# Delta-rule layer with quantised FFN on 8 cores: half of two gate blocks moved into the first delta rule, more store buffers for the quantised weights, next tile transposed on TensorE

## What was changed

- The quantised w_gate and w_up go out through six buffers, not four; two of the six lie over the junk output of ScalarE's sums. The last of the 16 units is clipped on VectorE instead of being signed on ScalarE. The first three halves of W_down are read for their sums as soon as their places in SBUF are free.
- The last two halves in the kept places (12 and 15) stay in SBUF and are quantised first, so 14 halves are read again and not 16. Signs of halves run two ahead of the GELUs.
- The next tile's normalised rows are transposed on TensorE after gate blocks 13 and 14 and taken by VectorE, not by DMA. The layer norm sits ahead of GELU 2 on ScalarE, not 3, and its power on GpSimd ahead of the load of gate block 4, not 9.
- The first 16 of the 32 matmuls of gate blocks 0 and 1 of the first tile are made in the last eight pairs of the first delta rule, four behind each pair, into two banks that these pairs leave free.

```diff
-    "wq_out": (4, 16),
+    "wq_out": (6, 16), "wq_d": (1, 1),
-    qo = [at(f"qo{i}", 136 + 4 * i, 4096, F8) for i in range(4)]
+    qo = [at(f"qo{i}", k0, 4096, F8) for i, k0 in enumerate((136, 140, 144, 148, 160, 164))]
-    units = [... for u in ((5, 6, 0, 1, 2, 3, 4, 7) if wi == 1 else WORD)]
+    units = [... for u in ((5, 6, 0, 4, 1, 2, 3, 7) if wi == 1 else WORD)]
...
         for g, (wi, key, u) in enumerate(units):
-            w.wait_ge(*s["wq_q"].at(g))
+            w.wait_ge(*s["wq_q"].at(g) if g < 15 else s["wq_d"].at())
...
+            if (wi, u) == (1, 0):
+                sp_d_sum(e, w, 0)
+            if (wi, u) == (1, 4):
+                sp_d_sum(e, w, 1)
+                sp_d_sum(e, w, 2)
...
         for wi in range(2):
+            if wi:
+                for g in (4, 5):
+                    w.wait_ge(*s["wq_out"].at(g))
...
-            for g in range(8 * wi, 8 * wi + 8):
+            for g in range(8 * wi, 8 * wi + 8 - wi):
                 w.wait_ge(*s["wq_mag"].at(g))
-                if g >= 4:
-                    w.wait_ge(*s["wq_out"].at(g - 4))
+                if g >= NQ:
+                    w.wait_ge(*s["wq_out"].at(g - NQ))
...
+        e.tensor_scalar(wt[:, :], wt[:, :], MAGIC, 1.0, ALU.subtract, ALU.min)
+        e.drain()
+        w.wait_ge(*s["wq_out"].at(15 - NQ))
+        e.tensor_scalar(qo[15 % NQ][:, :], wt[:, :], -1.0, None, ALU.max, saturate=False).then_inc(*s["wq_d"].mark())
...
-    DS_ACT = {9: 6, 16: 8, 23: 10, 30: 12, 37: 14}
-    DS_DVE = {12: 7, 19: 9, 26: 11, 33: 13, 39: 15}
+    DS_ACT = {9: 6, 16: 8, 23: 10, 33: 13, 36: 14}
+    DS_DVE = {12: 7, 19: 9, 26: 11, 30: 12, 39: 15}
...
-        for h in range(NH - 4, NH):
+        for h in (NH - 3, NH - 2):
             w.wait_ge(*s["ds_a" if h in DS_ACT.values() else "ds_v"].at(h))
...
+    KEPT = (12, 15)
+
+    def d_half(i):
+        return KEPT[i] if i < 2 else (i - 2 if i < 14 else i - 1)
+
+    def d_buf(i):
+        return dsb[KEPT[i] % 4] if i < 2 else dqb[(i - 2) % 4]
...
-            if h == H1_AT:
-                sp_h(e, w, 1)
...
-        if (key, u) == ("f1", 9):
+        if (key, u) == ("f1", 9 if it else 4):
             pool_ln(e, w, it + 1)
...
+    def gate_bank(it, m):
+        return f"D{(m if it else m + 2) % 4}"
+
+    HEAD_AT = 36
+
+    def pe_gate_head(e, w, n):
+
+        for j in range(4 * (n - HEAD_AT), 4 * (n - HEAD_AT) + 4):
+            m, k = divmod(j, 16)
+            b = gate_bank(0, m)
+            sl = ring_get(w, 0, "f1", m)
+            if k == 0:
+                bank_free(w, b)
+            if k == 8:
+                for o in range(8):
+                    w.wait_ge(*s["fs"].at(0, o))
+            e.matmul(ps[b][:, :], chunk(sl, k), gate_part(0, k), start=(k == 0), stop=False)
...
         for m in range(16):
-            b = f"D{m % 4}"
+            b = gate_bank(it, m)
             sl = ring_get(w, it, "f1", m)
-            bank_free(w, b)
+            head = it == 0 and m < 2
+            if not head:
+                bank_free(w, b)
             ring_last(it, "f1", m, b)
-            for k in range(32):
+            for k in range(16 if head else 0, 32):
...
+            if it == 0 and m in (13, 14):
+                pe_h(e, w, 1, 2 * m - 26)
+                pe_h(e, w, 1, 2 * m - 25)
...
                     pe_step(e, w, *steps[2 * n])
                     pe_step(e, w, *steps[2 * n + 1])
+                    if n >= HEAD_AT:
+                        pe_gate_head(e, w, n)
...
             if it == 0:
-                for h in range(3):
-                    dve_d_mag(e, w, h)
+                for i in range(2):
+                    dve_d_mag(e, w, i)
...
+                for c in range(NC):
+                    dve_h(e, w, 1, c)
...
+            if it == 0:
+                for i in range(2):
+                    act_d_sign(e, w, i)
             for m in range(16):
-                if m == (9 if it else 3) and front and back:
+                if m == (9 if it else 2) and front and back:
                     act_ln(e, w, t)
                 if back:
                     act_gelu(e, w, it, m)
-                if it == 0:
-                    act_d_sign(e, w, m)
+                if it == 0 and m < NH - 2:
+                    act_d_sign(e, w, m + 2)
```

More of the change, by code:

```diff
@@ L93 @@
     "const": (1, 16), "constg": (2, 16), "pre_pe": (1, 1), "pre_dve": (1, 1), "pre_act": (1, 1), "pre_dma": (1, 1),
-    "cast": (2, 16), "back": (6, 16), "wq_in": (8, 16), "wq_out": (4, 16), "wq_absA": (1, 1), "wq_mag": (1, 1), "wq_q": (1, 1),
+    "cast": (2, 16), "back": (6, 16), "wq_in": (8, 16), "wq_out": (6, 16), "wq_d": (1, 1), "wq_absA": (1, 1), "wq_mag": (1, 1), "wq_q": (1, 1),
     "ds_in": (4, 16), "ds_v": (1, 1), "ds_a": (1, 1), "ds_sum": (1, 1), "ds_sc": (1, 1), "onesd": (1, 16),
@@ L281, in program @@
     WORD = (0, 1, 2, 3, 6, 7, 4, 5)
-    units = [(wi, key, u) for wi, key in enumerate("gu") for u in ((5, 6, 0, 1, 2, 3, 4, 7) if wi == 1 else WORD)]
+    units = [(wi, key, u) for wi, key in enumerate("gu") for u in ((5, 6, 0, 4, 1, 2, 3, 7) if wi == 1 else WORD)]
     EARLY = (4, 7, 10, 13, 15, 6, 9, 12)
@@ L297, in pool_cast @@
         e.dma_start(slot(s_w[key], u), slot(w_hbm[key], u)).then_inc(*s["cast"].mark(i, slot=i % 2))
+    NQ = len(qo)
     N_CONST = len(CONSTS) + 11
@@ L358, in sp_pre @@
         for g, (wi, key, u) in enumerate(units):
-            w.wait_ge(*s["wq_q"].at(g))
-            e.dma_start(slot(s_w[key], u), qo[g % 4][:, :]).then_inc(*s["wq_out"].mark(g, slot=g % 4))
+            w.wait_ge(*s["wq_q"].at(g) if g < 15 else s["wq_d"].at())
+            e.dma_start(slot(s_w[key], u), qo[g % NQ][:, :]).then_inc(*s["wq_out"].mark(g, slot=g % NQ))
+            if (wi, u) == (1, 0):
[3 more added lines that the diff above has]
+                sp_d_sum(e, w, 2)
     def act_pre(e, w):
@@ L372, in act_pre @@
             e.drain().then_inc(*s["wq_absA"].mark(wi))
-            for g in range(8 * wi, 8 * wi + 8):
+            for g in range(8 * wi, 8 * wi + 8 - wi):
                 w.wait_ge(*s["wq_mag"].at(g))
-                if g >= 4:
-                    w.wait_ge(*s["wq_out"].at(g - 4))
-                e.activation(qo[g % 4][:, :], wsl[units[g][2]][:, :], AF.Sign, bias=epsb[:, 3:4], scale=1.0,
+                if g >= NQ:
+                    w.wait_ge(*s["wq_out"].at(g - NQ))
+                e.activation(qo[g % NQ][:, :], wsl[units[g][2]][:, :], AF.Sign, bias=epsb[:, 3:4], scale=1.0,
                              saturate=False).then_inc(*s["wq_q"].mark(g))
@@ L489, in program @@
     NH = 16
-    H1_AT = 7
-    DS_ACT = {9: 6, 16: 8, 23: 10, 30: 12, 37: 14}
-    DS_DVE = {12: 7, 19: 9, 26: 11, 33: 13, 39: 15}
+    DS_ACT = {9: 6, 16: 8, 23: 10, 33: 13, 36: 14}
+    DS_DVE = {12: 7, 19: 9, 26: 11, 30: 12, 39: 15}
     def sp_back(e, w, i):
@@ L505, in sp_d_sums, with sp_d_sum @@
             sp_back(e, w, i)
-        for h in range(NH):
+        for h in range(3, NH):
             if h in (4, 5, 6):
                 sp_back(e, w, h - 1)
[L509 to L512, removed]
-        for h in range(NH - 4, NH):
-            w.wait_ge(*s["ds_a" if h in DS_ACT.values() else "ds_v"].at(h))
+            sp_d_sum(e, w, h)
+        for h in (NH - 3, NH - 2):
+            w.wait_ge(*s["ds_a" if h in DS_ACT.values() else "ds_v"].at(h))
+    def sp_d_sum(e, w, h):
+        if h >= 4:
+            w.wait_ge(*s["ds_a" if h - 4 in DS_ACT.values() else "ds_v"].at(h - 4))
+        e.dma_start(dsb[h % 4][:, :], slot(w_hbm["d"], h // 2, 2048, h % 2 * 2048)
+                    ).then_inc(*s["ds_in"].mark(h, slot=h % 4))
     def dve_d_sum(e, w, h):
@@ L554, in dve_d_spread, with sp_d_in @@
         e.drain()
+    KEPT = (12, 15)
[3 more added lines that the diff above has]
+        return dsb[KEPT[i] % 4] if i < 2 else dqb[(i - 2) % 4]
+    def sp_d_in(e, w, i):
+        h = d_half(i)
+        e.dma_start(dqb[(i - 2) % 4][:, :], slot(w_hbm["d"], h // 2, 2048, h % 2 * 2048)
+                    ).then_inc(*s["dq_in"].mark(i, slot=(i - 2) % 4))
     def sp_d_quant(e, w):
@@ L560, in sp_d_quant, with dve_d_mag, act_d_sign @@
         w.wait_ge(*s["fl"].at(0, NC - 1))
-        for h in range(NH + 4):
-            if h == H1_AT:
-                sp_h(e, w, 1)
[L564 to L582, removed]
+        for i in (2, 3, 4):
+            sp_d_in(e, w, i)
+        for i in range(NH):
+            h = d_half(i)
+            w.wait_ge(*s["dq_q"].at(i))
+            e.dma_start(slot(s_w["d"], h // 2, 2048, h % 2 * 2048), dqo[i % 4][:, :]
+                        ).then_inc(*s["dq_out"].mark(i, slot=i % 4))
+            if 1 <= i < NH - 4:
+                sp_d_in(e, w, i + 4)
+    def dve_d_mag(e, w, i):
+        if i >= 2:
+            w.wait_ge(*s["dq_in"].at(i))
+        e.tensor_scalar(d_buf(i)[:, :], d_buf(i)[:, :], ffsc[:, 4:5], MAGIC, ALU.mult, ALU.add
+                        ).then_inc(*s["dq_mag"].mark(i))
+    def act_d_sign(e, w, i):
+        w.wait_ge(*s["dq_mag"].at(i))
+        if i >= 4:
```

(24 more changed lines are left out.)

## The computation

```python
h = layernorm(x)                                   # 16 x 2048 x 1024
q, k, v = silu(conv(h @ W_q)), silu(conv(h @ W_k)), silu(conv(h @ W_v))
beta = sigmoid(h @ W_b)
delta_out = delta_rule_chunkwise(q, k, v, beta)
fir_s, fir_l = conv(v, fir_short_w), conv(v, fir_long_w)
gate_in = concat([h, fir_s, fir_l, delta_out])     # 4096 wide
hid = gelu(gate_in @ W_fuse1 + b_fuse1)            # 2048 wide
logits = (hid @ W_fuse2 + b_fuse2).reshape(b, l, H, 4)
...                                                # the four streams mixed by them, rmsnorm
x = x + o @ W_o

def weight_quant(w):
    scale = 1.0 / clip(mean(abs(w)), 1e-5)
    return clip(round(w * scale), -1, 1) / scale
gate = silu(act_quant(y) @ weight_quant(w_gate).T) # y = layernorm(x)
up = act_quant(y) @ weight_quant(w_up).T
x = x + act_quant(gate * up) @ weight_quant(w_down).T
```

## Baseline

| | before |
|---|---|
| time, median of 3 runs | 3869.3 us (3863.37 to 4194.83) |
| profiled execution, its time | 3862.29 us |
| its span, slowest core | 3860.7 us (cores 3845.5 to 3860.7) |
| TensorE busy | 3420.4 us, 89% |
| VectorE / ScalarE busy | 46% / 42% |
| DMA | mean 142 GB/s over the span, 141 of it HBM |
| granted TensorE clock | 0.957 to 0.980 by core |

### Its profile

How to read it: one execution, slowest core, us unless ns; L and a number is a source line. 1 busy time by engine, 2 the same in 40 slices (tenths; PEclk the granted TensorE clock), 3 DMA queues, 4 the chain that set the end, 5 groups by cost and what they waited for, 6 DMA issues and landing times.

```text
span 3860.7 us, 63248 instructions; the slowest of 8 cores (3845.5 to 3860.7 us)
## 1 busy us (share of the span) xinstructions
PE 3420.4 (89%) x21175; PEld 1719.7 (45%) x21175; DVE 1787.4 (46%) x3780; ACT 1610.8 (42%) x2865; POOL 368.1 (10%) x559
## 2 busy tenths in 40 slices
PE   1056798999999999999999999999999999999799
PEld 0023444554445444544445444544445444544344
DVE  5525416661365406661366406661366407651343
ACT  3445436451364316451364316441464317541222
POOL 0100002000110002000110002000110002000100
PEclk9988899999999999999999999999999999999899
DMA  7898995845541565245531565145531565145224
GB/s 239 238 236 160 220 283 123 164 101 185 165 114 50 128 218 138 63 92 182 166 113 50 137 209 143 58 99 180 161 113 50 142 211 142 53 105 180 77 68 108
DMA packets 306016, 546.99 MB, mean 142 GB/s; under 512 B 224489, under 2 KB 224651, under 8 KB 273642
## 3 DMA queue, kind: packets, MB, share of 16 engines
q0 software_dynamic: 62384, 343.25, 31.1%
q1 hardware_dynamic: 242170, 182.92, 18.3%
q10 hardware_dynamic: 1152, 16.78, 1.5%
HBM read 487.12 MB, written 57.93 MB: 141 GB/s over the span
## 4 chain that ended last, share of the span: by engine, by line
PE 65%; DVE 11%; DVEq 6%; DMA 6%; issue 5%; ACT 4%; ACTq 2%; POOL 0%; SPq 0%; POOLq 0%
PE psD L1385 22%; PE psD L1626 14%; PE psD L1814 6%; PE psD L856 5%; PE psX L1830 3%; PE psY L1830 3%; DVE z L1699 2%; PE psD L885 2%; DMA wsl<-w_u 1%; DMA wsl<-w_g 1%; DMA s_wq<-ring 1%; DVEq L1288 1%; PE psX L1139 1%; PE psY L246 1%; DVE S_f L1291 1%
## 5 line engine op out<-in xcount | busy, mean ns | idle before, releaser
L1626 PE MATMUL psD<-ringq,yqf 128*128 128x512 fp8e4 x3984 | 971.7, 380 | 33.5 <-ACT tslc L1677 20.7
L1626 PEld LDWEIGHTS psD<-ringq,yqf 128*128 128x128 bf16 x3984 | 371.7, 98 | 379.8 <-issue 64.4
L1385 PE MATMUL psD<-ff,ring 128*128 128x512 bf16 x2048 | 463.1, 379 | 0.0
L856 PE MATMUL psD<-h,ring 128*128 128x512 bf16 x1536 | 363.1, 387 | 25.1 <-DMA ring<-w_v 21.6
L1397 ACT ACTIVATE hid<-psD,b1b 128x512 bf16<-128x512 f32 x128 | 87.9, 686 | 678.5 <-PE psD L1385 678.4
L1385 PEld LDWEIGHTS psD<-ff,ring 128*128 128x128 bf16 x2048 | 200.5, 98 | 242.1 <-issue 0.8
L1699 DVE SCALAR_TENSOR_TENSOR z<-psD,ystat,tslc 128x512 bf16<-128x512 f32 x256 | 191.8, 749 | 158.3 <-PE psD L1626 92.2
L1677 ACT ACTIVATE tslc<-psD,ystat 128x512 bf16<-128x512 f32 x256 | 175.6, 686 | 188.7 <-PE psD L1626 155.9
L1385 PE MATMUL psD<-h,ring 128*128 128x512 bf16 x1024 | 244.9, 382 | 0.6 <-DVE do_feat L264 0.6
L1385 PE MATMUL psD<-do_feat,ring 128*128 128x512 bf16 x1024 | 241.9, 379 | 0.0
L856 PEld LDWEIGHTS psD<-h,ring 128*128 128x128 bf16 x1536 | 143.0, 99 | 216.9 <-issue 70.4
(11 more groups left out here) (324 smaller groups left out, 5226.1 us busy)
## 6 DMA issues: line engine op xcount, KB each, us to landing
ring<-s_wf POOLq DMA_DIRECT2D x120, 1024.0 KB, 7.1
x<-x SPq DMA_DIRECT2D x16, 2048.0 KB, 12.1
ringq<-s_wg POOLq DMA_DIRECT2D x64, 512.0 KB, 3.7
ringq<-s_wu POOLq DMA_DIRECT2D x64, 512.0 KB, 3.6
ringq<-s_wd POOLq DMA_DIRECT2D x64, 512.0 KB, 4.0
wsl<-w_g SPq DMA_DIRECT2D x8, 2048.0 KB, 31.2
wsl<-w_u ACTq DMA_DIRECT2D x8, 2048.0 KB, 32.0
dsb<-w_d SPq DMA_DIRECT2D x16, 1024.0 KB, 24.4
```

What stands on the lines that cost most here:

```text
L856: i = e.matmul(ps[b][:, :], sl[:, k * 512 + (m % 4) * 128:k * 512 + (m % 4) * 128 + 128], h[:, k * 512:(k + 1) * 512], start=(k == 0), sto ...
L1385: i = e.matmul(ps[b][:, :], chunk(sl, k), part(k), start=(k == 0), stop=(k == 31))
L1626: i = e.matmul(ps[b][:, :], yqf[it % 2][:, k * 512 + t2 * 128:k * 512 + t2 * 128 + 128], sl[:, k * 512:(k + 1) * 512], start=(k == 0), sto ...
```

## Forecast, written ahead of the run

Bounds taken: weight quantising and stores, then DMA queues, an engine chain in the delta rule, TensorE in the gate. Terms -15, +4 and -7 were summed as -18 to -25 us: likeliest 3846 against 3869 us, range 3826 to 3864.

## On the chip

The edit hardly moved the run time (-0.28%).

| | before | changed |
|---|---|---|
| time, median of 14 runs | 3866.7 us | 3856.7 us |
| ratio, 95% interval | | 0.9972 [0.9962, 0.9982] |
| profiled execution, its time | 3862.3 us | 3858.0 us |
| its span, slowest core | 3860.7 us | 3856.4 us |

The kernel became 0.28% faster, about 11 us. The forecast was 3846 us with a range of 3826 to 3864: the time lies inside, at about half of the forecast gain. The two profiled executions lie nearer to each other (4.3 us) than the medians (10 us): executions of the changed kernel other than the profiled one took as little as 3849.6 us. In some executions the cores of one die show a lower granted clock and take longer; the ratios leave these out, and where a profiled execution was one of them, its stages are read from the other die.

The account below looks back on a forecast made before the run.

Parts of the forecast that it names:

- -15 us for the gate: First gate: GELU stop, moved matmuls, signs and TensorE transposes together were to change the time by about -15 us.
- +4 for the delta rule: First delta rule: 32 inserted gate matmuls cannot all fit into TensorE's idle time, lengthening the chain by 4 us.
- -7 for the first stage: Before the first projection: six buffers and VectorE's last unit save 7 to 9 us there; -7 counted, partly from earlier weight loads.
- The 8.0 us stop: First gate: TensorE's stop for a GELU queued behind the layer norm should go with the earlier GpSimd power, -8.0 us.
- The wait ahead of the logits: End of the first gate: signs no longer end beside the last GELU, so some 2 of 4.3 us go.
- Taking 32 matmuls out: First gate: two runs of 16 matmuls, 3.6 us each, leave it, counted at -7 us.
- The transposes, forecast at +2.4 us: First gate: transposing the next tile on TensorE adds four times 0.6 us, +2.4 us.
- The way to the other side: Early gate blocks each wait some 5 us for loads, delta rule lengthens 2 us a pair: about 3880 us.

## Looking back

### Why the prediction came out with the right sign and about twice the size

**The main cause of the outcome.** The kernel is 0.28% faster because the first gate is shorter: 121.3 us from its start to the logits on the median core, 129.6 before. It holds in spite of a delta rule that is 4.4 us longer. The gate could not give more because DMA, with which W_down is read beside it, was full (share 1.00, 291 GB/s): with a quarter of those bytes the gate took 112.1 us on every core, with one wait of 0.3 us, and the whole kernel 0.9938 of the time before, not 0.9972.

**The sum.** The forecast's three terms, -15 us for the gate, +4 for the delta rule and -7 for the first stage, add to -18 us. Its likeliest time of 3846 us stands for -23, and no term gives the other 5. It was also counted from 3869.3 us, the median of three executions, where 14 give 3866.7.

**The gate, forecast at -15 us: mis-sized, measured -8.3.** The 8.0 us stop, a GELU behind a layer norm whose shift waited 24.4 us for a power on GpSimd, went: the wait is 1.3 us. With DMA eased, 112.1 us is 17.5 under 129.6, a little more than the -15, so with the reads out of the way the sum held. The wait ahead of the logits, forecast at -2, is gone too (2.2 us on the median core before). The step that failed was to take TensorE as what bounds this stage. Beside it the halves of W_down come one every 8.4 to 8.6 us in both kernels, and TensorE uses one every 7.1 us when it does not wait. The 8 us stop had given each later half that much more time. Without it, 5.7 to 8.1 us of shorter waits took its place on every core, and on the slowest core they run from a read over rounding, sign and GELU to TensorE. Taking 32 matmuls out had the same fate: with them back in the gate it took 124.9 us, so they brought 3.6 of 7 us. The other 4.7 us of the 8.3 are there without them. With only the power moved and the transposes on TensorE the gate was not shorter than before (127.5 to 130.9 us on four cores), so what else the change does there seems to be needed for them: the signs two halves ahead of the GELUs, and 14 halves read again, not 16. No run took these alone.

**The delta rule, forecast at +4 us: right in size, wrong in cause.** It was put down to the 32 matmuls in TensorE's idle time. Measured +4.4 us; but without the 32 matmuls it was still 133.0 us against 130.15, so they cost 1.5 us and the other 2.9 come with the rest of the change. It is neither the early reads of W_down (134.3 us with the matmuls in place and these reads late), nor the six buffers (130.6 alone), nor the power and the transposes (130.0 on four cores). The order in which VectorE and ScalarE sum the halves of W_down is new there, which could do it; no run took it alone. The kernel without the 32 matmuls lags behind the one before (both core 7) by 0.7 us at 62 us into the stage, by 2.4 at 107, and by 3.2 at its end; between the first two lie the two sums that changed places, so they can explain a part and not the whole. That the matmuls cost so little goes with the clock: the granted clock near the end of the stage was 0.79 with them, and 0.57 without them as well as before.

**The first stage, forecast at -7 us: not shown.** Six buffers and the clip on VectorE did start the projection 8.4 us earlier (200.6 against 209.0 us). The forecast had said that DMA behind it would hand on only a part, and then counted nearly all. With these two edits alone the kernel took 1.0013 [0.9993, 1.0033] of the time before, and TensorE's waits for the query and value weights add to 30.0 us on the median core, where they were 24.6. In the changed kernel the delta rule began at 308.1 us, 4.4 earlier. But the same code up to there began it at 308.5 and at 315.0 us in two executions on another chip, and the code before at 312.5, 314.1 and 318.3 us in three (the last on four cores), so a single pair does not settle how many microseconds are gained. Reading three halves of W_down early only moves the wait from the value weights to the query weights (23.2 us in one piece); with them read late the waits add to 31.5 us on the median core, 28.0 with them early, and the time was 0.9979.

**The transposes, forecast at +2.4 us: the price was right and the point missed.** On TensorE a batch of eight takes 0.6 us, four of them 2.4. But they are what lets the early layer norm pay. With only the power moved, and the transposes still on DMA, the kernel was 0.76% slower: four transposes held the sync queue for 58 us on the slowest core, not 9.5, and VectorE waited 59 us for a half of W_down whose read stands behind them in the same queue. With the power moved and the transposes on TensorE, and nothing else of the change, it was 0.17% faster (0.9983 [0.9972, 0.9994]). As the gate in that run's profile was not shorter than before, it stays open in which stage this smaller gain lies.

**Behind the logits** the changed kernel's profile takes 3.6 us more than that of before, which no term had. It lies within the spread of single executions: 3276.3 us in the kernel before, 3277.6 with only the power moved and 3282.8 with only the two edits of the first stage, against 3277.8 to 3280.0 us in the changed kernel and its three variants.

**The way to the other side** was a ring that starves gate block 4. It did not come: no wait of TensorE for a gate block stands in the changed kernel's trace. The danger of the early layer norm lay in the sync queue.

The Trainium skill, VectorE: DVE Perf Modes, section Rules for kernel authors, says to transpose 128x128 on TensorE if a PSUM destination is acceptable, and by DMA otherwise; these runs agree, with 1.0076 and 0.9983 of the time before, each on its own chip, for the two ways when the layer norm is early. The Trainium skill's Advanced Engine Details and Errata, section X-Bar Transpose (TRN2), has transpose DMAs as fast as regular ones. In this kernel that did not hold beside full queues: 58 us for the issue of four, where the plain transfers just ahead of them in that queue took 0.3 to 0.7 us each to issue, at a DMA share of 1.08 to 1.23 over 500 to 560 us and only 123 to 143 GB/s in those windows.

### What to carry to other kernels

When a stop of one engine is to be taken away, ask what else had time from it: here the reads of W_down did, and 8 us of one stop came back as 6 to 8 us of small ones. Before counting an earlier start as gain, add up the waits for loads in the stage behind it; a stage that waits for loads can give the earlier start back, as six buffers alone did here (5.4 us earlier, no gain). Two edits can have a sign only together: an early layer norm cost 0.76% with its transposes in the queue of the weight reads, and won 0.17% with them on TensorE.

### What the runs showed of the hardware that was not expected

- Four DMA transposes of 128x1024 bf16 took 8.6 to 10.7 us of the sync queue's issue time on the eight cores when they began 39 to 41 us after the gate's start, during TensorE's stop, and 31 to 71 us (58 on the slowest) when they began 25 to 27 us after it, in the layer norm's new place. On the slowest core DMA moved 123 to 143 GB/s in the windows from 500 to 560 us, where it had moved 293 in the 20 us ahead. What in the transfers collides was not tried.
- 32 matmuls of 128x512 put into a stage where TensorE waited for other engines made it only 1.5 us longer, with the granted clock at 0.79 in a window there, not 0.57.
- Beside the gate, with the DMA share at 0.99 to 1.00 and 293 to 297 GB/s moved in all, W_down's halves of 1 MB came one every 8.4 to 8.6 us (core 6 of the changed kernel over 486 to 563 us, core 7 of the kernel before over 508 to 578 us).
